# Transposing the attention output for the feed-forward stage: by DMA instead of on TensorE

**Profiler page.** One profiled execution on the slowest core, in us unless ns is written; L12 is line 12 of the kernel. 1 busy time (PEld: TensorE's weight loads), 2 busy tenths in 40 slices (PEclk: granted clock), 3 DMA queues, 4 the chain that ended last, 5 costly groups with the idle time before them and its releaser, 6 DMA issues. The chain is left out here.

```text
span 1159.0 us, 13479 instructions; the slowest of 8 cores (1147.5 to 1159.0 us)
## 1 busy us (share of the span) xinstructions
PE 677.3 (58%) x3237; PEld 266.7 (23%) x3237; DVE 348.8 (30%) x969; ACT 326.5 (28%) x949; POOL 21.5 (2%) x37
## 2 busy tenths in 40 slices
PE   0488888765556556655555656542790692395293
PEld 0133333321112212211111212111330241142141
DVE  0122322122222222222222222226137316505514
ACT  0111222343333333333333333211231232132132
POOL 2000000000000000000000000000000000000000
PEclk9997778656666666665666666665796597599597
DMA  9877330142322323333232232310001001001001
GB/s 126 136 111 108 54 58 1 37 69 60 69 61 63 74 62 70 72 56 74 60 73 60 60 71 62 69 28 0 1 19 55 1 1 73 1 1 55 19 1 73
DMA packets 124874, 61.98 MB, mean 53 GB/s; under 512 B 112640, under 2 KB 112768, under 8 KB 124800
## 3 DMA queue, kind: packets, MB, share of 16 engines
q1 hardware_dynamic: 111968, 35.16, 14.2%
q0 software_dynamic: 12832, 25.96, 12.2%
HBM read 43.01 MB, written 8.39 MB: 44 GB/s over the span
## 5 line engine op out<-in xcount | busy, mean ns | idle before, releaser
L497 ACT ACTIVATE p<-psc,konst 128x384 bf16<-128x384 f32 x272 | 155.3, 576 | 311.0 <-PE psc L485 300.0
L565 PE MATMUL po<-pt,vt 128*64 128x128 bf16 x408 | 63.5, 289 | 177.7 <-DMA pt<-p16n 177.7
L479 PE MATMUL psc<-maskq,ident 128*128 128x384 bf16 x272 | 106.4, 425 | 34.9 <-ACT p L497 29.9
L602 PE MATMUL pwo<-w16o,ao 128*128 128x512 bf16 x272 | 96.5, 518 | 22.4 <-DVE ao L585 22.4
L585 DVE CAST ao<-po 128x512 bf16<-128x512 f32 x34 | 23.5, 691 | 205.2 <-PE po L570 205.2
L565 PEld LDWEIGHTS po<-pt,vt 128*64 128x64 bf16 x408 | 36.0, 141 | 213.2 <-issue 213.2
L879 PE MATMUL pr<-w16r,xr 128*128 128x512 bf16 x256 | 64.5, 419 | 32.0 <-DVE xk L858 31.8
L265 PE MATMUL paT<-ident,x16t 128*128 128x128 bf16 x224 | 47.8, 246 | 52.4 <-DMA x16t<-xpad 43.3
L373 PE MATMUL paP<-xfm,w16q 128*128 128x512 bf16 (+1 forms) x320 | 68.3, 380 | 1.5 <-issue 1.2
L524 DVE TENSOR_SCALAR p16n<-p,rall 128x384 bf16<-128x384 bf16 x272 | 65.3, 308 | 0.1
L570 PE MATMUL po<-pt,vt 128*64 128x128 bf16 x408 | 64.9, 291 | 0.0
(11 more groups left out here) (83 smaller groups left out, 713.6 us busy)
## 6 DMA issues: line engine op xcount, KB each, us to landing
x<-xpad POOLq DMA_DIRECT2D x17, 512.0 KB, 3.8
out<-out SPq DMA_DIRECT2D x16, 512.0 KB, 2.6
x16t<-xpad POOLq DMA_DIRECT2D x5, 1024.0 KB, 11.3
pt<-p16n SPq DMA_TRANSPOSE x136, 2.7
w16q<-wq POOLq DMA_DIRECT2D x1, 2048.0 KB, 30.0
w16o<-wo POOLq DMA_DIRECT2D x1, 2048.0 KB, 52.2
w16r<-wr POOLq DMA_DIRECT2D x1, 2048.0 KB, 22.6
w16kf<-wkf POOLq DMA_DIRECT2D x1, 2048.0 KB, 22.1
```

Of the source, the lines that this page charges most:

```text
L479: e.matmul(psc[:, HH % 3, 0:WIN], ident[:, :], maskq[:, :], start=True, stop=False)
L497: e.activation(p16[:, tau % 2, h, :], psc[:, H % 3, 0:WIN], AF.Exp, bias=konst[:, 0:1], accum_out=sall[:, h:h + 1]).then_inc(bEX.sem, 1)
L565: last = e.matmul(po[0:64, slot * 128:(slot + 1) * 128], lhs, pt16[:, slot_a, c * 128:(c + 1) * 128], start=(c == 0), stop=(c == 2), tile_ ...
L602: e.matmul(pwo[:, nh * 512:(nh + 1) * 512], ao16[:, tau % 2, kc, :], w16o[:, kc, nh * 512:(nh + 1) * 512], start=(kc == 0), stop=False)
```

**Starting point.**

| what | value |
|---|---|
| time, median of 2 runs | 1169.11 us (1162.32 to 1175.89) |
| the profiled execution's own time | 1160.53 us |
| its span, slowest core (core 4) | 1159.0 us |
| TensorE matmuls busy | 677.3 us (58%) |
| VectorE busy | 348.8 us (30%) |
| ScalarE busy | 326.5 us (28%) |
| feed-forward stage | 775 us to the end |

**Reference program.**

```python
x = _layernorm(x + attn(x))              # (4, 4096, 1024), 16 heads, window 256
# feed-forward
x_prev = jnp.concatenate([jnp.zeros((B, 1, C), x.dtype), x[:, :-1, :]], axis=1)
xr = mu_r * x + (1.0 - mu_r) * x_prev
xk = mu_k * x + (1.0 - mu_k) * x_prev
r = jax.nn.sigmoid(jnp.einsum('btc,dc->btd', xr, W_r))
k = jnp.einsum('btc,dc->btd', xk, W_k)
k_act = jnp.square(jax.nn.relu(k))
out = r * jnp.einsum('btc,dc->btd', k_act, W_v)
x = _layernorm(x + out)
```

**Modification.** The 40 identity matmuls and 40 copies of each head are replaced by five DMA transposes issued from SyncE: one of the tile before the group into a new tile `ybt`, four straight into `yfm`. VectorE then copies one column of `ybt` into `yfm`. The token columns of `yfm` start at 16 instead of 1, and `pyf` is gone. Separately, the norm's input `z32c` gets two buffers, with its waits changed to match.

```diff
--- before.py
+++ after.py
@@ -739,7 +739,7 @@
         nc.finalize()
         return nc
     with (
-        nc.sbuf_tensor("yfm", [128, 8, 513], BF16) as yfm,
+        nc.sbuf_tensor("yfm", [128, 8, 528], BF16) as yfm,
         nc.sbuf_tensor("d16", [128, 512], BF16) as d16,
         nc.sbuf_tensor("xr16", [128, 8, 512], BF16) as xr16,
         nc.sbuf_tensor("xk16", [128, 8, 512], BF16) as xk16,
@@ -747,10 +747,10 @@
         nc.sbuf_tensor("krelu", [128, 1, 512], BF16) as krelu,
         nc.sbuf_tensor("kact16", [128, 8, 512], BF16) as kact16,
         nc.sbuf_tensor("g32", [128, D], F32) as g32,
-        nc.sbuf_tensor("z32c", [128, D], F32) as z32c,
+        nc.sbuf_tensor("z32c", [128, 2, D], F32) as z32c,
         nc.sbuf_tensor("out32", [128, 2, D], F32) as out32,
+        nc.sbuf_tensor("ybt", [128, 8, 128], BF16) as ybt,
         nc.sbuf_tensor("lnt2", [128, 8], F32) as lnt2,
-        nc.psum_tensor("pyf", [128, 2, 512], F32) as pyf,
         nc.psum_tensor("pr", [128, 2, 1024], F32) as pr,
         nc.psum_tensor("pk", [128, 2, 512], F32) as pk,
         ExitStack() as cst,
@@ -758,6 +758,7 @@
         cT = Chan(nc, cst, "cT")
         cTeS = Chan(nc, cst, "cTeS")
         cTeV = Chan(nc, cst, "cTeV")
+        ctrs = [Chan(nc, cst, "cTR%d" % i) for i in range(2)]
         cMXV = Chan(nc, cst, "cMXV")
         cMXG = Chan(nc, cst, "cMXG")
         cPRS = Chan(nc, cst, "cPRS")
@@ -785,57 +786,32 @@
         for G in range(NFG):
             head = Sched()
             tail = Sched()
-            for chx in range(NCHUNK):
-                vt = cT.post()
-                war = cte_toks[vt - 3] if vt > 2 else None
-                def fb_t(e, G=G, chx=chx, vt=vt, war=war):
-                    if war is not None:
-                        wtok(e, war)
-                    if G == 0:
-                        src = yE[:, chx * 128:(chx + 1) * 128]
-                    else:
-                        src = qy[:, 4 * G - 1, chx, :]
-                    e.matmul(pyf[:, vt % 2, 0:128], src, ident[:, :],
-                             start=True, stop=True).then_inc(cT.sem, 1)
-                head.emit("tensor", fb_t)
-                cTeV.post()
-                cte_toks.append(cTeV.tok())
-                def fb_e(e, G=G, chx=chx, vt=vt, mxt=mx_all_tok):
-                    e.wait_ge(cT.sem, vt)
-                    if mxt is not None:
-                        wtok(e, *mxt)
-                    e.tensor_copy(yfm[:, chx, 0:1], pyf[:, vt % 2, 127:128]) \
-                        .then_inc(cTeV.sem, 1)
-                head.emit("vector", fb_e)
-            for k in range(4):
-                for chx in range(NCHUNK):
-                    vt = cT.post()
-                    war = cte_toks[vt - 3] if vt > 2 else None
-                    def fm_t(e, G=G, k=k, chx=chx, vt=vt, war=war):
-                        if war is not None:
-                            wtok(e, war)
-                        e.matmul(pyf[:, vt % 2, 0:128],
-                                 qy[:, 4 * G + k, chx, :], ident[:, :],
-                                 start=True, stop=True).then_inc(cT.sem, 1)
-                    head.emit("tensor", fm_t)
-                    eng = "scalar" if chx % 2 == 0 else "vector"
-                    ech = cTeS if eng == "scalar" else cTeV
-                    ech.post()
-                    cte_toks.append(ech.tok())
-                    def fm_e(e, G=G, k=k, chx=chx, vt=vt, eng=eng, ech=ech,
-                             mxt=mx_all_tok):
-                        e.wait_ge(cT.sem, vt)
-                        if mxt is not None:
-                            wtok(e, *mxt)
-                        dst = yfm[:, chx, 1 + 128 * k:129 + 128 * k]
-                        src = pyf[:, vt % 2, 0:128]
-                        if eng == "scalar":
-                            e.copy(dst, src).then_inc(ech.sem, 1)
-                        else:
-                            e.tensor_copy(dst, src).then_inc(ech.sem, 1)
-                    head.emit(eng, fm_e)
-            vte_all = (cTeS.tok(), cTeV.tok())
-
+            trcc = ctrs[G % 2]
+            vtr = trcc.post(80)
+            def fyt(e, G=G, trcc=trcc, vtr=vtr, mxt=mx_all_tok):
+                last = None
+                e.wait_ge(trcc.sem, vtr - 80)
+                if mxt is not None:
+                    wtok(e, *mxt)
+                if G == 0:
+                    e.dma_start(ybt[:, :, :],
+                                yE.ap().rearrange("p (a b) -> p a b", b=128),
+                                transpose=True).then_inc(trcc.sem, 16)
+                else:
+                    e.dma_start(ybt[:, :, :], qy[:, 4 * G - 1, :, :],
+                                transpose=True).then_inc(trcc.sem, 16)
+                for k in range(4):
+                    e.dma_start(
+                        yfm[:, :, 16 + 128 * k:144 + 128 * k],
+                        qy[:, 4 * G + k, :, :],
+                        transpose=True).then_inc(trcc.sem, 16)
+            head.emit("sync", fyt)
+            cTeV.post()
+            def fb_e(e, G=G, vtr=vtr, trcc=trcc):
+                e.wait_ge(trcc.sem, vtr)
+                e.tensor_copy(yfm[:, :, 15:16], ybt[:, :, 127:128]).then_inc(cTeV.sem, 1)
+            head.emit("vector", fb_e)
+            vte_all = ((trcc.sem, vtr), cTeV.tok())
             mix_s = Sched()
             for chx in range(NCHUNK):
                 vmx = cMXV.post()
@@ -847,16 +823,16 @@
                     if chx >= 1 or G >= 1:
                         e.wait_ge(cMXV.sem, vmx - 1)
                     dsync = sfV.post()
-                    e.tensor_sub(d16[:, :], yfm[:, chx, 1:513],
-                                 yfm[:, chx, 0:512]).then_inc(sfV.sem, 1)
+                    e.tensor_sub(d16[:, :], yfm[:, chx, 16:528],
+                                 yfm[:, chx, 15:527]).then_inc(sfV.sem, 1)
                     e.wait_ge(sfV.sem, dsync)
                     rsync = sfV.post()
                     e.scalar_tensor_tensor(xr16[:, chx, :], d16[:, :],
-                                           mur_s[:, chx:chx + 1], yfm[:, chx, 0:512],
+                                           mur_s[:, chx:chx + 1], yfm[:, chx, 15:527],
                                            ALU.mult, ALU.add).then_inc(sfV.sem, 1)
                     e.wait_ge(sfV.sem, dsync)
                     e.scalar_tensor_tensor(xk16[:, chx, :], d16[:, :],
-                                           muk_s[:, chx:chx + 1], yfm[:, chx, 0:512],
+                                           muk_s[:, chx:chx + 1], yfm[:, chx, 15:527],
                                            ALU.mult, ALU.add).then_inc(cMXV.sem, 1)
                 mix_s.emit("vector", fmx)
             vmx_all = (cMXV.tok(),)
@@ -960,18 +936,20 @@
                 idx = 4 * G + ts
                 def fz2(e, G=G, ts=ts, vg=vg, idx=idx):
                     e.wait_ge(cG.sem, vg)
+                    if idx >= 2:
+                        e.wait_ge(cO.sem, idx - 1)
                     if idx >= 1:
-                        e.wait_ge(cO.sem, idx)
+                        e.wait_ge(cVAR2.sem, idx)
                     e.scalar_tensor_tensor(
-                        z32c[:, :], g32[:, :], 1.0,
+                        z32c[:, idx % 2, :], g32[:, :], 1.0,
                         qy[:, 4 * G + ts, :, :].rearrange("p a b -> p (a b)"),
                         ALU.mult, ALU.add,
                         accum_out=lnt2[:, 0:1]).then_inc(cZ2.sem, 1)
                 tail.emit("vector", fz2)
                 vsq2 = cSQ2.post()
-                def fsq2(e, vz2=vz2):
+                def fsq2(e, vz2=vz2, idx=idx):
                     e.wait_ge(cZ2.sem, vz2)
-                    e.activation(g32[:, :], z32c[:, :], AF.Square,
+                    e.activation(g32[:, :], z32c[:, idx % 2, :], AF.Square,
                                  accum_out=lnt2[:, 1:2]).then_inc(cSQ2.sem, 1)
                 tail.emit("scalar", fsq2)
                 vvar2 = cVAR2.post()
@@ -1005,7 +983,7 @@
                              e.tensor_scalar(lnt2[:, 7:8], lnt2[:, 2:3],
                                              lnt2[:, 6:7], -1.0,
                                              ALU.mult, ALU.mult))
-                    e.tensor_scalar(out32[:, idx % 2, :], z32c[:, :],
+                    e.tensor_scalar(out32[:, idx % 2, :], z32c[:, idx % 2, :],
                                     lnt2[:, 6:7], lnt2[:, 7:8],
                                     ALU.mult, ALU.add).then_inc(cO.sem, 1)
                 tail.emit("vector", fo)
```

**Forecast.** The prediction took the feed-forward stage as one chain without overlap between groups. Gains of 48 + 5 = 53 us, taken from 1160.5 us (profiled) and 1169.1 us (median), leave 1107 to 1116, about 1112 us; range 1100 to 1127 us.

**After the run.** Run time went down by 4.9%.

| what | before | after |
|---|---|---|
| median | 1166.33 us (10 runs) | 1107.29 us (11 runs) |
| ratio, 95% interval | | 0.9506 (0.947 to 0.9541) |
| profiled execution's own time | 1160.53 us | 1105.67 us |
| its span, slowest core | 1159.0 us (core 4) | 1104.1 us (core 7) |
| feed-forward stage in it, first head to the end | 775.05 to 1159.0: 384.0 us | 775.47 to 1104.1: 328.6 us |

The medians also hold a few executions in which one die ran slower; the ratios leave these out. In the two profiled executions the earlier stages end at the same place (775.05 and 775.47 us), so the whole gain lies in the feed-forward stage: 384.0 - 328.6 = 55.4 us.

The account below looks back on a forecast made before the run.

Parts of the forecast that it names:

- Three heads give back about 48 us, 16.1 us each: Feed-forward heads 1 to 3: transposes run beside the `pr` matmuls, giving back about 16.1 us each, 48 us.
- Head 0 has nothing to run beside: First feed-forward head: its transposes stay on the path, against 15.5 us before; a gain of 5 us or loss of 3.
- five landings in a row: Head 0's slower case: its five DMA transposes land one after another, 18 us against 15.5, a loss of 3 us.
- The case that went into the sum: Head 0: four issues and one landing make 10 us against 15.5 us, a gain of 5 us.
- The second `z32c` buffer gives nothing: Norm input in the feed-forward stage: no gain from two buffers, since VectorE's order stays norm after norm.
- `pr` starts as well without the transposes ahead of it: `pr` matmuls of the tails: a cold start is as good, 15.99 us in the last tail against 15.86.
- VectorE's new wait, ahead of the squares in its list, does not hold them up: VectorE in heads 1 to 3: squares are needed only after the `pr` matmuls (15.9 us) and first `pk` group.
- Slower if the five transposes take some 35 us: Slower case, chance 0.02: squares held up about 17 us per group, head 0 grows 20 us; 22 us lost, 1190 us.
- The sum: 53 us, about 1112 us: Whole kernel: 48 + 5 = 53 us off 1160.5 us (profiled) and 1169.1 us (median), about 1112 us.
- The two terms: Feed-forward stage: 48 us from heads 1 to 3 and 5 us from head 0.

**Why the prediction was right.**

The main cause: in the kernel before, the transposes of the next group stood on the one chain of the feed-forward stage, between the end of VectorE's mix and the `pr` matmuls that were ready to run; as DMA transposes they run beside `pr`. The gap between the last `xk` of the mix and the first `pr` matmul was 16.6, 16.3 and 16.7 us where heads 1 to 3 stood (a head is the transposes of one group) and is 0.24, 0.35 and 0.45 us after: 49.6 - 1.0 = 48.6 us of the 55.4 us by which the feed-forward stage became shorter (384.0 to 328.6 us).

Two runs show that it is the overlap. When TensorE was made to wait for the five DMA transposes before `pr`, with everything else as changed, the gaps came back at 9.0, 9.1 and 9.3 us and the stage grew by 26.0 us. So with the transposes still on the path the change would have given 22 us of the 48.6, because five DMA transposes (9 us) are shorter than 40 matmuls and 40 copies through two buffers (16.5 us). And when ten transposes stood in place of five in each of the three heads, about 15.6 us of them, almost as long as an old head, the gaps stayed at 0.24, 0.35 and 0.44 us and the stage at 328.7 us. So beside `pr` the length of the transposes did not count, and the overlap alone accounts for the 48.6 us.

Point by point:

- *Three heads give back about 48 us, 16.1 us each.* Right: 48.6 us.
- *Head 0 has nothing to run beside; four issues and one landing make 10 us, a gain of 5 us on 15.5, or five landings in a row 18 us, a loss of 3.* The case that went into the sum was the right one, its gain a little low. The head went from 15.8 us (775.05 to the first mix at 790.87) to 8.9 us, a gain of 7.0 us, and with head 0 alone put back on TensorE the stage was 6.3 us longer. The term was mis-sized mainly because issue and landing were scaled by the number of blocks, from six to eight: 1.6 and 3.6 us were estimated, 1.31 and 3.3 us measured.
- *The second `z32c` buffer gives nothing.* Right, and it costs a little: VectorE's list still goes product, z, variance, output, tile after tile, so no tile can start early, and its idle time ahead of `z32c` rose from 2.6 to 4.0 us. With one buffer put back the kernel's ratio to the time before was 0.9509 against 0.9506, the same within the noise, and the stage took 327.4 us against 328.6.
- *`pr` starts as well without the transposes ahead of it.* Right. The four `pr` groups took 15.86, 16.31, 16.35 and 15.99 us before and 15.47, 15.60, 16.90 and 16.09 after. The granted clock was 0.50 (its lower level, 1.2 GHz) during the old transposes as during the mix, so they had not warmed the engine for `pr`.
- *VectorE's new wait, ahead of the squares in its list, does not hold them up.* Right: its longest wait was 9.3 us, beside `pr` groups of 15.5 us and longer. With ten transposes in each of heads 1 to 3 the wait grew to 16.0 us, and VectorE still had 2.3 us or more to spare before the first square.
- *Slower if the five transposes take some 35 us.* They took 8.9 us in head 0, so that case did not arise. Its price was not tried beyond the doubled transposes.
- *The sum: 53 us, about 1112 us.* The two terms measured 48.6 + 7.0 = 55.6 us; the rest of the stage (the four mixes, the four tails and the gap before the last tail) is 0.2 us longer in all, which makes the 55.4 us. The forecast lay 5 us above the measured 1107.29 us for two reasons: the gain was put 2 us too small, nearly all of it in head 0, and half of the forecast started from 1169.11 us, a median of two runs. From the profiled 1160.53 us the 53 us lead to 1107.5 us; 1105.67 us were measured.

By the ratio the gain is 0.0494 x 1166.33 = 57.6 us, with an interval from 53.5 to 61.8 us, so the stage's 55.4 us agree with it.

What no run tried is to keep the transposes on TensorE with more buffers, or to start a head before the mix ahead of it ends; so the runs show what the overlap gave, not that DMA is the only way to it.

**What to carry to other kernels.**

Read where a piece of work stands on the chain before you move it: here faster transposes alone, still on the path, would have given 22 us, and the same transposes beside a matmul stage that needed nothing from them gave 48.6 us. Beside that stage their length did not count up to twice the five transposes; how much room a transfer has there can be tried by doubling it. A second buffer needs an order of the engine's list that lets the next tile begin; here the list finishes one tile before the next, and the buffer only added waits.

**What the hardware showed that was not expected.**

The issue of a DMA transpose on SyncE hardly grew with its size: 1.21 us for six 128x128 blocks, 1.23 to 1.31 us for eight, and the landing went from 2.7 to 3.3 us. The landing grew by about a fifth for a third more blocks, the issue by less than a tenth. With ten transposes in a row, the DMA engines were busy at a share of 0.89 and moved 170 GB/s over the 15.4 us stretch of that run's first `pr`:

```profile
803.60:819.00 15.40, 15.33 (x65) 6.67 (x66) 0.00 (x0) 3.07 (x3) 0.00 (x0) 0.90 0.89 170
```

At a share of 1 that would be about 190 GB/s, an estimate. Whether the issue or the transfer set the pace of the transposes was not told apart. The Trainium skill's page "DMA: Bandwidth & Descriptors" (section "Latency and other measured facts") gives 261 GB/s for a DMA transpose with a non-contiguous middle dimension. This trace shows less, in a stretch in which six of the ten transposes write a contiguous tile and four write into `yfm` with a step between the chunks.

The same page (section "DMA Transpose (X-bar)", "Constraints") lists 32-byte alignment in SBUF for such a transpose. The changed kernel's token columns start at element 16 of 2 bytes, 32 bytes into the tile, which keeps to it; no run here shows what another start would do.

The new start moves VectorE's reads from columns 0 and 1 to columns 15 and 16. The two mixes now read at the odd column 15 where they read at 0 before, and it cost nothing: 752 and 746 ns after, 751 and 744 before. The subtraction, which has one operand at an odd column in both kernels, took 427 ns after and 426 before.
